# A mixture-of-experts block: the routing between attention and experts, rebuilt in five places

## What was changed

The router's product gives logits with tokens on partitions, so that the transposes and one copy go. Weights by expert (`cw`) are worked out on GpSimd. Counts and tile starts are added to one slot number before the one-hot product and the sum. The selectors are made token tile by token tile with operations that take a scalar per partition, on VectorE and GpSimd, and TensorE waits for each. The first gather reads its indices from `slot_idx` itself. TensorE does transposes of the identity, whose result nobody reads, in four places.

```diff
-                dve.tensor_copy(logits_t[:, bass.ds((n * TT + t) * P, P)],
-                                h_bank(t, tail)[0:E, 0:P]).then_inc(lg_done, 1)
+                dve.tensor_copy(logits[:, bass.ds(n * TT + t, 1), :].rearrange("p a e -> p (a e)"),
+                                h_bank(t, tail)[:, 0:E]).then_inc(lg_done, 1)
...
-            link(dve.tensor_copy(logits[:, :, :], bank[3][:, 0:NT * E].rearrange("p (t e) -> p t e", e=E)))
...
-            link(dve.tensor_tensor(prod[:, :, :, :], oh[:, :, :, :], wk[:, :, :].unsqueeze(3).to_broadcast(NE4), ALU.mult))
-            link(dve.tensor_tensor(cw[:, :, :], prod[:, 0, :, :], prod[:, 1, :, :], ALU.add))
...
-            link(dve.tensor_tensor(prod[:, :, :, :], oh[:, :, :, :],
-                                   base[:, :].unsqueeze(1).unsqueeze(1).to_broadcast(NE4), ALU.mult))
-            link(dve.tensor_reduce(base_f[:, :, :], prod[:, :, :, :], AX.X, ALU.add))
+            link(dve.scalar_tensor_tensor(out=slot_no[:, :, :], in0=base[:, :].unsqueeze(1).to_broadcast(NE3), scalar=float(P),
+                                          in1=bank[0][:, 0:NT * E].rearrange("p (t e) -> p t e", e=E),
+                                          op0=ALU.mult, op1=ALU.add))
+            link(dve.tensor_tensor(prod[:, :, :, :], oh[:, :, :, :], slot_no[:, :, :].unsqueeze(1).to_broadcast(NE4),
+                                   ALU.mult))
+            link(dve.tensor_reduce(rank[:, :, :], prod[:, :, :, :], AX.X, ALU.add))
...
-            link(dve.tensor_tensor(tile_f[:, :, :], tile_f[:, :, :], base_f[:, :, :], ALU.add))
-
-            link(dve.tensor_tensor(oh_tile[:, :, :, :], iota_tile[:, :].unsqueeze(1).unsqueeze(1).to_broadcast(OH4),
-                                   tile_f[:, :, :].unsqueeze(3).to_broadcast(OH4), ALU.is_equal))
...
-                link(dve.tensor_tensor(oh_place[:, c, :, :], iota_p[:, :].unsqueeze(1).to_broadcast([P, NT, P]),
-                                       place_f[:, c, :].unsqueeze(2).to_broadcast([P, NT, P]), ALU.is_equal))
-                place_step[c] = step[0]
-
-            dve.wait_ge(rt_pe, 3)
-            link(dve.tensor_copy(tv[:, :], bank[2][:, 0:SLOTT]))
-            link(dve.tensor_scalar(tz[:, :], tv[:, :], 0.0, pidx[:, 0:1], ALU.is_equal, ALU.mult))
-            link(dve.scalar_tensor_tensor(out=tz[:, :], in0=tv[:, :], scalar=-1.0, in1=tz[:, :],
+                for t in range(NT):
+                    if c == 0:
+                        dve.tensor_scalar(tok_tile[:, c, t, :], iota_tile[:, :], tile_f[:, c, t:t + 1], tok1[:, t:t + 1],
+                                          ALU.is_equal, ALU.mult)
+                    dve.tensor_scalar(oh_place[:, c, t, :], iota_p[:, :], place_f[:, c, t:t + 1], None,
+                                      ALU.is_equal).then_inc(entry, 1)
+
+            dve.wait_ge(rt_pe, 2)
+            link(dve.tensor_scalar(tz[:, :], bank[2][:, 0:SLOTT], 0.0, pidx[:, 0:1], ALU.is_equal, ALU.mult))
+            link(dve.scalar_tensor_tensor(out=slot_idx[:, :], in0=bank[2][:, 0:SLOTT], scalar=-1.0, in1=tz[:, :],
                                           op0=ALU.add, op1=ALU.add))
-            link(dve.tensor_copy(slot_idx[:, :], tz[:, :]))
...
+            pool.wait_ge(rt, weight_step[0])
+            pool.tensor_tensor(w_oh[:, :, :, :], oh[:, :, :, :], wk[:, :, :].unsqueeze(3).to_broadcast(NE4),
+                               ALU.mult).then_inc(rt_pool, 1)
+            pool.wait_ge(rt_pool, 13)
+            pool.tensor_tensor(cw[:, :, :], w_oh[:, 0, :, :], w_oh[:, 1, :, :], ALU.add).then_inc(cw_ready, 1)
+
             pool.wait_ge(rt, tile_step[0])
-            for c in range(TOPK):
-                pool.tensor_tensor(tok_tile[:, c, :, :], oh_tile[:, c, :, :],
-                                   tok1[:, :].unsqueeze(2).to_broadcast([P, NT, SLOTT]), ALU.mult).then_inc(rt_pool, 1)
+            for t in range(NT):
+                pool.tensor_scalar(tok_tile[:, 1, t, :], iota_tile[:, :], tile_f[:, 1, t:t + 1], tok1[:, t:t + 1],
+                                   ALU.is_equal, ALU.mult).then_inc(entry_tok, 1)
...
-            pool.tensor_copy(g_idx[:, :], slot_idx[:, 0:1]).then_inc(idx_0, 1)
-            pool.wait_ge(idx_0, 1)
-            gather()
+            gather(slot_idx[:, 0:1])
...
+            def stay_busy(n, psum):
+
+                for _ in range(n):
+                    pe.transpose(psum[:, 0:P], ident[:, :], ident[:, :])
...
-                    mm = pe.matmul(h_bank(t, tail)[0:E, 0:P], gate_w[:, k, :], ht[:, t % 2, k, :],
+                    mm = pe.matmul(h_bank(t, tail)[:, 0:E], ht[:, t % 2, k, :], gate_w[:, k, :],
...
-            pe.wait_ge(dgam, NT)
-            logits_by_token(range(NT - TT))
             router(NB - 1, TT - 1, tail=True)
-            logits_by_token(range(NT - TT, NT)).then_inc(rt_pe, 1)
+            stay_busy(22, bank[7])
...
             mm.then_inc(rt_pe, 1)
+            stay_busy(16, bank[7])
 
             for c in range(TOPK):
-                pe.wait_ge(rt_pool, 13 + c)
-                pe.wait_ge(rt, place_step[c])
                 for t in range(NT):
+                    pe.wait_ge(entry, c * NT + t + 1)
+                    if c == 1:
+                        pe.wait_ge(entry_tok, t + 1)
                     mm = pe.matmul(bank[2][:, 0:SLOTT], oh_place[:, c, t, :], tok_tile[:, c, t, :],
                                    start=(c == 0 and t == 0), stop=(c == TOPK - 1 and t == NT - 1))
             mm.then_inc(rt_pe, 1)
 
 
+            stay_busy(22, bank[7])
             pe.wait_ge(tables, 1)
...
             slot_rows(0)
+            stay_busy(6, bank[7])
```

More of the change, by code:

```diff
@@ L61, in flamingo_gated_block @@
         ident = sb("ident", [P, P])
-        logits_t = sb("logits_t", [E, TOK])
+        logits = sb("logits", [P, NT, E])
         gate_w = sb("gate_w", [P, KC, E])
@@ L76, in flamingo_gated_block @@
         iota_p = sb("iota_p", [P, P], F16)
-        tok1 = sb("tok1", [P, NT], F16)
+        tok1 = sb("tok1", [P, NT])
         pidx = sb("pidx", [P, 1])
@@ L172, in flamingo_gated_block @@
         NE3, NE4, OH4 = [P, NT, E], [P, TOPK, NT, E], [P, TOPK, NT, SLOTT]
-        logits = sb("logits", NE3, F32, pr)
         eq = sb("eq", NE3, F32, pr)
@@ L189, in flamingo_gated_block @@
         place_i = sb("place_i", [P, TOPK, NT], I32, pr)
-        tile_f = sb("tile_f", [P, TOPK, NT], F16, pr)
-        place_f = sb("place_f", [P, TOPK, NT], F16, pr)
-        base_f = sb("base_f", [P, TOPK, NT], F32, pr)
+        tile_f = sb("tile_f", [P, TOPK, NT], F32, pr)
+        place_f = sb("place_f", [P, TOPK, NT], F32, pr)
+        slot_no = sb("slot_no", NE3, F32, pr)
+        w_oh = sb("w_oh", NE4, F32, pr)
         cmp_n = sb("cmp_n", [P, E, 16], F32, pr)
@@ L200, in flamingo_gated_block @@
         oh_place = sb("oh_place", [P, TOPK, NT, P], F16, pr)
-        oh_tile = sb("oh_tile", OH4, F16, pr)
         tok_tile = sb("tok_tile", OH4, F16, pr)
-        tv = sb("tv", [P, SLOTT], F32, pr)
         tz = sb("tz", [P, SLOTT], F32, pr)
@@ L236, in flamingo_gated_block @@
         x1_store, h_store, pad_store = sem("x1_stored"), sem("h_stored"), sem("pad_rows_stored")
+        entry, entry_tok = sem("slot_entries_placed"), sem("slot_entries_token")
         rt, rt_pool, rt_act, rt_pe = (sem(n) for n in ("routing_vector", "routing_pool", "routing_act", "routing_product"))
@@ L242, in flamingo_gated_block @@
         gu_hi, gu_split, dn_h, dn_split = (sem(n) for n in ("gu_hi_done", "gu_split_done", "down_hi_done", "down_split_done"))
-        idx_0, idx_g, idx_s, gath, scat = (sem(n) for n in ("first_index", "gather_index", "scatter_index", "rows_gathered", "rows_scattered"))
+        idx_g, idx_s, gath, scat = (sem(n) for n in ("gather_index", "scatter_index", "rows_gathered", "rows_scattered"))
         gt_tr, gt_h, gt_l = sem("slot_rows_transposed"), sem("slot_rows_hi"), sem("slot_rows_lo")
@@ L575, in _, with bc @@
             dve.wait_ge(rt_pool, 12)
-            dve.wait_ge(rt_pe, 1)
-            link(dve.tensor_copy(logits[:, :, :], bank[3][:, 0:NT * E].rearrange("p (t e) -> p t e", e=E)))
+            dve.wait_ge(lg_done, TT + NT)
+            def bc(ap):
+                return ap.to_broadcast(NE3)
             def choose(c, lg, m):
@@ L602, in _ @@
             link(dve.tensor_tensor(wk[:, 1, :], wk[:, 1, :], wk[:, 0, :], ALU.mult))
-            link(dve.tensor_tensor(prod[:, :, :, :], oh[:, :, :, :], wk[:, :, :].unsqueeze(3).to_broadcast(NE4), ALU.mult))
-            link(dve.tensor_tensor(cw[:, :, :], prod[:, 0, :, :], prod[:, 1, :, :], ALU.add))
-            dve.sem_inc(cw_ready, 1)
-            dve.wait_ge(rt_pe, 2)
-            link(dve.tensor_tensor(prod[:, :, :, :], oh[:, :, :, :],
[L609 to L614, removed]
+            weight_step[0] = step[0]
+            dve.wait_ge(rt_pe, 1)
             link(dve.tensor_tensor(cmp_n[:, :, :], bank[0][:, NT * E:(NT + 1) * E].unsqueeze(2).to_broadcast([P, E, 16]),
@@ L627, in _ @@
```

(24 more changed lines are left out.)

## The program it belongs to

```python
x = x + tanh(g_xattn) * attention_block(layernorm(x), ctx)       # x: 4 x 512 tokens, H = 512
x = x + tanh(g_ffn) * experts(layernorm(x))

def experts(x):                                  # 2048 tokens, E = 8 experts, I = 1024, K = 2
    probs = softmax(x @ gate_weight.T)           # (2048, 8)
    top_v, top_i = top_k(probs, 2)
    top_v = top_v / top_v.sum(-1, keepdims=True)
    combine_w = one_hot(top_i) weighted by top_v
    for e in range(8):
        gate, up = split(x @ gate_up[e].T, 2)
        out += combine_w[:, e] * ((silu(gate) * up) @ down[e].T)
```

## Baseline

| what | before |
|---|---|
| profiled execution, its own time | 987.01 us |
| span of its profile | 984.8 us |
| TensorE busy | 92% of the span |
| VectorE / ScalarE / GpSimd busy | 46% / 39% / 26% |
| last logits copied, 8 x 128 | starts at 270.11 us |
| first instruction of the choice of experts | starts at 271.10 us |
| product for the counts on TensorE | 275.31 to 276.51 us |
| slot list ready, first gather on its way | 292.00 us, 292.59 us |
| gathered rows there | 296.02 us |
| first expert product starts | 298.81 us |
| TensorE from 320 to 338 us, granted clock 1.00 | 85 matmul instructions in 18 us |

### Its profile

The page is one execution under the profiler, slowest core; times in us unless marked ns, Lnnn a source line. Parts: engine busy times, 40 slices in busy tenths (PEclk is TensorE's granted clock), DMA queues, the critical chain, the costliest instruction groups (busy, mean ns, idle before and its releaser), DMA issues.

```text
span 984.8 us, 14350 instructions
## 1 busy us (share of the span) xinstructions
PE 910.5 (92%) x4217; PEld 714.1 (73%) x4218; DVE 450.3 (46%) x767; ACT 381.1 (39%) x717; POOL 257.3 (26%) x305
## 2 busy tenths in 40 slices
PE   4979999997819999999999999999999999999994
PEld 4746767664607888888888888888888888888883
DVE  5648778676586121261361352721452253217211
ACT  3555655643413222352452443522442253236221
POOL 4034627274231111122122122211131121122111
PEclk9999999997858999999999999999999999999997
DMA  7030121202636211171272262622352145121121
GB/s 305 13 117 0 71 102 48 79 37 93 240 114 269 43 21 32 33 276 33 42 267 37 60 245 43 240 61 40 105 204 32 21 134 186 21 42 22 21 43 21
DMA packets 27905, 93.92 MB, mean 95 GB/s; under 512 B 5424, under 2 KB 5424, under 8 KB 21104
## 3 DMA queue, kind: packets, MB, share of 16 engines
q1 hardware_dynamic: 18528, 72.03, 19.6%
q0 software_dynamic: 8640, 20.62, 11.0%
q10 hardware_dynamic: 720, 1.07, 0.3%
HBM read 75.03 MB, written 18.68 MB: 95 GB/s over the span
## 4 chain that ended last, share of the span: by engine, by line
PE 86%; DVE 4%; issue 3%; DMA 3%; ACT 2%; POOL 1%; SPq 0%; DVEq 0%; POOLq 0%; ACTq 0%
PE bank L255 76%; PE bank L1312 3%; DMA xs<-in_x 2%; PE bank L1299 2%; DVE rden L402 1%; PE bank L1138 1%; PE bank L1150 1%; PE bank L1184 1%; PE bank L1102 1%; PE bank L1171 1%; ACT hs L896 1%; DVE st_a L361 0%; DVE r_lo L406 0%; DMA xg<-h_rows,g_idx 0%; POOL tok_tile L822 0%
## 5 line engine op out<-in xcount | busy, mean ns | idle before, releaser
L255 PE MATMUL bank<-g_hi,gt_hi 128*128 128x512 f32 x592 | 237.5, 401 | 1.6 <-DVE gt_lo L662 1.6
L255 PE MATMUL bank<-g_hi,gt_lo 128*128 128x512 f32 x592 | 234.5, 396 | 0.0
L255 PE MATMUL bank<-g_lo,gt_hi 128*128 128x512 f32 x592 | 234.4, 396 | 0.0
L692 DVE TENSOR_TENSOR hid<-silu,bank 128x256 f32<-128x256 f32 x148 | 61.5, 420 | 309.0 <-ACT silu L1064 308.9
L1064 ACT ACTIVATE silu<-bank 128x256 f32<-128x256 f32 x148 | 56.6, 382 | 255.7 <-PE bank L255 253.5
L255 PEld LDWEIGHTS bank<-g_hi,gt_hi 128*128 128x128 f32 x592 | 111.6, 188 | 27.6 <-issue 2.0
L255 PEld LDWEIGHTS bank<-g_hi,gt_lo 128*128 128x128 f32 x592 | 111.4, 188 | 27.2
L255 PEld LDWEIGHTS bank<-g_lo,gt_hi 128*128 128x128 f32 x592 | 111.7, 189 | 25.8
L854 POOL COPY g_idx<-slot_idx 128x1 int32 x37 | 6.8, 183 | 471.3 <-ACT w_nxt L1078 471.3
L255 PE MATMUL bank<-dn_hi,hd_hi 128*128 128x512 f32 x296 | 126.4, 427 | 0.0
L255 PE MATMUL bank<-dn_lo,hd_hi 128*128 128x512 f32 x296 | 116.6, 394 | 0.0
(11 more groups left out here) (228 smaller groups left out, 1288.1 us busy)
## 6 DMA issues: line engine op xcount, KB each, us to landing
raw<-in_w_exp SPq DMA_DIRECT2D x48, 1024.0 KB, 5.3
raw<-in_w_attn SPq DMA_DIRECT2D x4, 1024.0 KB, 13.4
xs<-in_x SPq DMA_DIRECT2D x4, 1024.0 KB, 6.7
xr<-in_x SPq DMA_DIRECT2D x4, 1024.0 KB, 5.9
out_rows<-xr SPq DMA_DIRECT2D x16, 256.0 KB, 2.2
h_rows<-dh SPq DMA_DIRECT2D x16, 256.0 KB, 2.1
rows<-in_b_rows ACTq DMA_DIRECT2D x1, 1024.0 KB, 13.4
c_raw<-in_ctx_t SPq DMA_DIRECT2D x1, 640.0 KB, 3.8
```

Source lines behind the costliest of these rows:

```text
L255: mm = eng.matmul(psum, a(k), b(k), start=(first and k == 0 and j == 0), stop=(last and k == n - 1 and j == 2))
L692: dve.tensor_tensor(hid[:, p, :], silu[:, p, :], bank[p][:, 256:512], ALU.mult).then_inc(hid_done, 1)
```

## Forecast, written ahead of the run

The prediction took the dependent steps from the last logits (270 us) to the first expert product (298.81 us) as the bound; 1.5 + 0.45 + 0.8 + 2.3 + 1.2 + 2.0 = 8.2 us gave 983.5 us, range 979.5 to 987.5.

## Timing with the edit

New time over old: 0.995, so faster.

The changed kernel took 984.54 us (median of nine executions, 983.54 to 987.46); the kernel before 987.6 us (median of nine, 984.1 to 992.07; the three executions that gave 991.68 us are among them, the other six have a median of 986.8). The two medians lie 3.1 us apart. The ratio on record is 0.995 with a 95% interval of 0.993 to 0.997 (the quotient of these medians would be 0.9969), so the change saves 3 to 7 us in 988. The profiled execution took 983.54 us with a span of 981.8 us; before, the span was 984.8 us. In two later series the kernel before had medians of 990.63 and 988.92 us: its executions run from 984.38 to 993.68 us, which is wider than the gain.

A forecast was written before the change was run, and what follows sets the result against it.

The forecast's parts named there:

- likeliest outcome of the three: Whole kernel: faster by over 0.5%, chance 0.77; the others were within 0.5% at 0.20 and slower by over 0.5% at 0.03.
- Logits: End of the router: twelve transposes, the last ones and the copy with its wait go, swapped products cost the same; 1.5 us.
- Weights moved to GpSimd: Routing after the choice of experts: VectorE is freed for 0.9 us, of which 0.45 counts because TensorE's counts end at 276.51.
- one slot number: Slot arithmetic: saves a product with the one-hot, a sum and an addition, for one new operation; 0.8 us.
- Selectors: Tile selector to product end, 9.2 us before: VectorE's 48 instructions take 5 to 8 us, GpSimd's sixteen alongside; gain 2.3 us.
- Slot list, gather and low half: After the selectors: two operations less 0.5 us, index copy 0.45; with VectorE's low half and a quicker transpose, 1.2 us in all.
- Clock in the first tile: First expert products: filled pauses raise the clock from 0.76, worth 2.7 us, less 0.7 for VectorE being late; 2.0 us.
- The way to the other side: Strongest rival: small instructions make selectors 14 us, fillers run at half clock into gathered rows, clock stays low; about 993 us.

## Review

### Why the prediction was right in its time and wrong in its parts

The main cause of the measured gain is twofold. First the filler transposes, products of the identity that nobody reads and that TensorE does where it would wait: they bring its granted clock to 1.00 before the first expert product. Put alone into the kernel before, they shortened the stretch from the end of attention to the second expert tile by 2.18 us in the trace; with them left out of the changed kernel it was 1.33 us longer. In all five traces with fillers the clock is at 1.00 before the first expert product, in the two without them only 3 and 5 us after it. Second the shorter slot arithmetic, with the weights by expert moved to GpSimd: from the choice of experts to the tile numbers VectorE took 5.13 us instead of 6.63. No run changed this part alone, but the five traces that have it show 4.91 to 5.21 us and the two without it 6.62 and 6.63. With small gains at the slot list and the gather it comes to 3.93 us in the traces and to a ratio of 0.995.

Of the 8.2 us forecast 4.3 are missing. The router ran at half clock, which turned 1.5 us of gain into a loss of 0.2, and the selectors gave 0.1 us instead of 2.3.

Point by point:

- **Time and range.** I forecast 983.5 us in 979.5 to 987.5; measured were 984.54. I forecast a gain of 8.2 us, though, from 991.68 us, and the traces show 3.9. The time came out close because the kernel before, with six more executions, has a median of 987.6 us and not 991.68: the error in the gain and that in the starting point cancelled, and that is luck. The likeliest outcome of the three was a gain of over 0.5%; the ratio, 0.995, stands on that border, and its interval reaches to both sides of it.
- **Logits, forecast 1.5 us: this step failed.** It said that the transposes and the copy go and that the router's products with swapped operands cost the same. The transposes went, but the choice of experts began 12.64 us after the last batch's normalisation instead of 12.46. TensorE was at half clock (granted 0.50) from 262.9 to 276.6 us, where the kernel before had it back at full clock after 3.4 us, and the last two router products, 1.04 us each before, took 3.42 us together. With the products moving 128 columns instead of 8, the same weight loads kept, the clock came back after 3.4 us in the profile, the choice began 10.30 us after the normalisation, 2.2 us earlier than before, and the kernel took 980.19 us (median; two of seven executions took 984 and 985). That the width is what kept the clock low is likely from this, with one profile of each kernel, and not proved. The step priced the products in time at the old clock, and didn't ask whether they would leave the clock as it was. At an equal clock the operands' order indeed costs nothing: the eight records of one router product took 0.95 us at full clock in an attention batch, against 1.04 before, and 1.72 at half clock, against 1.88.
- **Weights moved to GpSimd, 0.45 us, and one slot number, 0.8 us: right.** 1.50 us were saved up to the tile numbers. Of these 0.51 went to the two instructions for the places, which now stand behind the tile numbers; 0.23 for the addition of the base, which stood there before, is saved too: 1.22 in all, against 1.25.
- **Selectors, forecast 2.3 us: mis-sized.** I put VectorE's 48 instructions at 0.1 to 0.2 us each, and 5 to 8 us in all; but 48 at 0.2 us make 9.6, so the sum was wrong where the price was not. They took 8.8 us, 0.18 each (0.365 us for a pair, 0.18 for a single one), and GpSimd's sixteen 0.54 each instead of 0.3 to 0.5. From the first selector to the end of their product it took 9.1 us instead of 9.2. With the selectors built in whole again, the kernel took 984.39 us, and the stretch up to the slot list was 0.12 us longer. With all of them on VectorE a pair still took 0.365 us, so the two engines didn't hinder each other. The pipelining works, TensorE being done 0.3 us after the last selector; but it hides only 0.5 us of TensorE's 0.74, and VectorE's 8.8 us are 0.4 longer than the 8.4 from the tile selector's start to the end of GpSimd's product before.
- **Slot list, gather and low half, forecast 1.2 us: right.** From the product's end to the first expert product it took 6.84 us instead of 7.88, so 1.04. The two operations less gave 0.45 us instead of 0.5; gathering straight from the slot list gave 0.24 instead of 0.45.
- **Clock in the first tile, forecast 2.0 us: right.** 17.41 became 15.65 us, 1.76, and VectorE did become late for the first hidden transpose, for which TensorE sat idle 0.40 us. How much this term is worth changes with the execution: in the profile of the changed kernel without fillers the clock rose 3 us after the first product, where it was 5.4 us in the kernel before, and the fillers were then worth 1.33 us in all.
- **The way to the other side** (small instructions at 0.3 and 0.8 us, fillers running into the gathered rows, 993 us) didn't come: VectorE's instructions cost 0.18 us and GpSimd's 0.54, and the 22 fillers behind the slot product, though at half clock until 293.6 us, ended at 294.4 us, 0.3 us ahead of the rows.

### What to carry to other kernels

A matmul's price holds at a granted clock, so a change of its shape has to be followed in the windows behind it: here the new router products took out work, and with them TensorE stayed at half clock for nearly 14 us. Filler products were worth their place here, ahead of a long full-rate stretch, and ended before the data arrived; they gave 1.3 to 2.2 us, once. Cutting one large VectorE operation into per-tile ones to let the next engine start pays only if the pieces' cost from start to start, 0.16 to 0.20 us in the two sizes measured here, times their number is clearly below the large one. And a price per instruction has to be multiplied out before the gain is taken from it.

### What the runs showed of the hardware that was not expected

- With TensorE busy without a gap on router products of 8 moving columns, transposes and then fillers, the granted clock stayed at 0.50 for 13 to 14 us in three profiles, and rose about 5 us after the fillers had begun. Without fillers, where TensorE waits through much of the routing, it stayed there for 37 us. With products of 128 columns it was at 0.50 for 3 to 4 us and then at 1.00, in all three profiles.
- A VectorE instruction on 42 f16 elements with two per-partition scalars takes 0.29 us and the next starts 0.20 us after it; one on 128 elements with one such scalar takes 0.24 us, and the next starts 0.16 us after it, or 0.18 where all are of this kind. GpSimd needs 0.54 us for the first.
- The same program reached the end of attention 5.7 us apart in two executions (258.64 and 264.29 us, with a mean clock ahead of it of 0.97 and 0.94), which is more than the 3.9 us of the change. In thirty executions of the kernel before the time ran from 984.38 us at a mean clock of 0.973 to 993.34 us at 0.963.
